# Expert scatter-adds in pairs, with shared tokens folded by a matmul, and gathers six experts ahead

**Profile.** The page is one execution under the profiler, slowest core; times in us unless marked ns, Lnnn a source line. Parts: engine busy times, 40 slices in busy tenths (PEclk is TensorE's granted clock), DMA queues, the critical chain, the costliest instruction groups (busy, mean ns, idle before and its releaser), DMA issues.

```text
span 706.0 us, 14880 instructions
## 1 busy us (share of the span) xinstructions
PE 550.9 (78%) x5252; PEld 437.2 (62%) x5252; DVE 288.1 (41%) x731; ACT 275.2 (39%) x643; POOL 242.9 (34%) x241
## 2 busy tenths in 40 slices
PE   1488699999799877899300698879988888889992
PEld 0235566666567557666200587778878787778991
DVE  4442362644536224777999322222222122222221
ACT  1144375556465443454200143323333333334440
POOL 7565053334221014233100223444434434434532
PEclk9999999999999999999855599999999899999997
DMA  3047326355453563567797167878887788784322
GB/s 100 22 131 210 94 81 159 103 142 124 120 143 86 143 111 79 159 220 229 276 415 290 38 209 227 258 219 249 259 266 239 208 263 261 248 247 90 54 44 23
DMA packets 97388, 120.76 MB, mean 171 GB/s; under 512 B 58688, under 2 KB 79040, under 8 KB 91200
## 3 DMA queue, kind: packets, MB, share of 16 engines
q1 hardware_dynamic: 81920, 90.25, 40.3%
q0 software_dynamic: 15424, 29.90, 17.6%
HBM read 88.66 MB, written 31.46 MB: 170 GB/s over the span
## 4 chain that ended last, share of the span: by engine, by line
PE 33%; DMA 32%; DVE 10%; issue 10%; SPq 6%; POOL 4%; ACT 4%; POOLq 0%; DVEq 0%; ACTq 0%
DMA out<-work,y_t 21%; PE att_ps L779 8%; PE att_ps L614 6%; DMA work<-xn_dram,y_t 5%; PE bank L596 4%; PE bank L652 4%; DMA qkv_dram<-work 3%; DVE y_t L1183 3%; SPq L360 2%; SPq L366 2%; DMA big<-qkv_dram 2%; PE att_ps L716 2%; PE bank L792 2%; PE att_ps L634 1%; PE bank L578 1%
## 5 line engine op out<-in xcount | busy, mean ns | idle before, releaser
L779 PE MATMUL att_ps<-work,big 128*128 128x128 f32 x1536 | 194.2, 282 | 0.0
L779 PEld LDWEIGHTS att_ps<-work,big 128*128 128x128 f32 x1536 | 184.8, 197 | 1.5 <-issue 0.2
L1007 ACT ACTIVATE work<-att_ps,y_t 128x128 f32<-128x128 f32 x384 | 109.4, 368 | 177.6 <-PE att_ps L779 177.6
L551 POOL DMA_INDIRECT out<-work,y_t x48 | 76.0, 1584 | 166.9 <-DMA out<-work,y_t 103.3
L596 PE MATMUL bank<-work 128*128 128x512 f32 x192 | 91.5, 603 | 0.5 <-ACT work L852 0.5
L473 POOL DMA_DIRECT2D qkv_dram<-work x48 | 27.4, 572 | 157.1 <-ACT work L865 102.0
L1267 DVE TENSOR_SCALAR work<-bank,y_t 128x128 f32<-128x128 f32 x96 | 29.2, 346 | 110.4 <-PE bank L792 110.4
L543 POOL DMA_INDIRECT work<-xn_dram,y_t x48 | 47.5, 990 | 69.6 <-DVE y_t L1244 55.3
L634 PE MATMUL att_ps<-big,prob_t 128*32 128x64 f32 x1024 | 53.7, 386 | 5.4 <-ACT prob_t L884 5.4
L634 PEld LDWEIGHTS att_ps<-big,prob_t 128*32 128x32 f32 x1024 | 47.3, 146 | 15.7 <-issue 7.8
L1275 DVE TENSOR_SCALAR work<-bank,y_t 128x256 f32<-128x256 f32 x48 | 23.2, 484 | 80.2 <-PE bank L800 70.7
(11 more groups left out here) (131 smaller groups left out, 620.8 us busy)
## 6 DMA issues: line engine op xcount, KB each, us to landing
big<-W SPq DMA_DIRECT2D x48, 1024.0 KB, 5.2
qkv_dram<-work POOLq DMA_DIRECT2D x48, 256.0 KB, 2.9
big<-qkv_dram SPq DMA_DIRECT2D x192, 64.0 KB, 2.9
big<-W SPq DMA_DIRECT2D x48, 256.0 KB, 6.3
work<-h_dram SPq DMA_DIRECT2D x16, 256.0 KB, 3.0
out<-work SPq DMA_DIRECT2D x16, 256.0 KB, 3.0
xn_dram<-work SPq DMA_DIRECT2D x16, 256.0 KB, 2.2
h_dram<-work POOLq DMA_DIRECT2D x28, 128.0 KB
```

What stands on the lines that cost most here:

```text
L551: pool.indirect_dma_start(out=out, out_offset=bass.IndirectOffsetOnAxis(ap=tok_idx[:, e:e + 1], axis=0), in_=y_sb[:, e % 4, :], in_offset= ...
L779: last = pe.matmul(h_bank[2 * k + half][:, q * P:(q + 1) * P], w1[:, h, ss, mh * P:(mh + 1) * P], xgT[:, k, h * P:(h + 1) * P], start=(h = ...
L1007: last = sc.activation(act[:, k, n, :], h_bank[2 * k + half][:, q * P:(q + 1) * P], ACT.Gelu, bias=b1_sb[:, bass.ds(e * SUB * MH + n, 1)])
```

**Starting point.**

- median of 3 runs: 711.38 us (699.59 to 713.74)
- the profiled execution: 707.83 us, span 706.0 us
- expert stage: about 394 us to the end
- TensorE busy, matmuls: 550.9 us (78%)
- VectorE busy: 288.1 us (41%)
- ScalarE busy: 275.2 us (39%)
- GpSimd busy: 242.9 us (34%)
- mean granted TensorE clock: 0.935 of full speed
- chain that ended last: DMA out<-work,y_t: 21% of the span

**Computes.**

```python
h = A[x] @ B                                     # 4096 tokens of 256 values
h = h + attention(layernorm(h))                  # 16 heads of 16, chunks of sequence
xf = layernorm(h).reshape(-1, 256)               # T = 4096
# the mixture of experts: 48 experts, each picks its own tokens
cap = int(1.5 * T / 48)                          # 128 tokens for each expert
logits = xf @ Wr.T
vals, idx = top_k(logits.T, cap)                 # an expert never picks a token twice
w = softmax(vals, axis=-1)
xg = xf[idx]
hh = gelu(einsum('ecd,esdm->ecsm', xg, W1) + b1[:, None])    # S = 4, D = M = 256
y = einsum('ecsm,esmk->ecsk', hh, W2) + b2[:, None]          # K = 64
y = y.reshape(48, cap, 256) * w[..., None]
out = zeros_like(xf).at[idx.reshape(-1)].add(y.reshape(-1, 256))   # two experts may share a token
return h + out
```

**Change tried.** Experts 2p and 2p + 1 form a pair, and their adds may be in flight together. TensorE and VectorE compare the tokens of the two: `later_rows` lays the second expert's tokens on a diagonal, `spread_rows` brings them to all partitions by a matmul, `same_rows` compares them with the first expert's tokens. `fold` multiplies the resulting 0/1 matrix with the first expert's rows, and the product is added to the second expert's rows. A row of the first expert whose token is also the second's goes to a spare row behind the 4,096 of `out`, so the two adds never write the same row. The first add of a pair waits for all earlier pairs; the second waits for no other add of its own pair. GpSimd now issues the gather of expert e ahead of the add of expert e - 6. The transposes of gathered tokens all go to `bank[0]` now, since `bank[1]` holds the new products.

```diff
             def add_out(e):
+                pair = e // 2
+                if e % 2 == 0:
+                    pool.wait_ge(e_red, pair + 1)
+                    rows = red_idx[:, pair:pair + 1]
+                else:
+                    rows = tok_idx[:, e:e + 1]
                 pool.wait_ge(e_y_sb, e + 1)
-                if e > 0:
-                    pool.wait_ge(e_out, 16 * e)
-                pool.indirect_dma_start(out=out, out_offset=bass.IndirectOffsetOnAxis(ap=tok_idx[:, e:e + 1], axis=0),
+                if pair > 0:
+                    pool.wait_ge(e_out, 16 * 2 * pair)
+                pool.indirect_dma_start(out=out, out_offset=bass.IndirectOffsetOnAxis(ap=rows, axis=0),
                                         in_=y_sb[:, e % 4, :], in_offset=None, compute_op=ALU.add).then_inc(e_out, 16)
 
-            for e in range(NX + 4):
+            ahead = 6
+            for e in range(NX + ahead):
                 if e < NX:
                     fetch(e)
-                if e >= 4:
-                    add_out(e - 4)
+                if e >= ahead:
+                    add_out(e - ahead)
...
             def tokens_transpose(e, k, s):
                 pe.wait_ge(e_xg[s], 16 * ((e - s) // 4 + 1))
-                wait_from_first(pe, e_xgT_sb, e - 1)
+                wait_from_first(pe, e_xgT_sb, e)
                 for h in range(NH2):
-                    last = pe.transpose(bank[k][:, h * P:(h + 1) * P], xg[:, s, h * P:(h + 1) * P], ident[:, :])
+                    last = pe.transpose(bank[0][:, h * P:(h + 1) * P], xg[:, s, h * P:(h + 1) * P], ident[:, :])
                 last.then_inc(e_xgT, 1)
...
+            def spread_rows(e, pair):
+
+                pe.wait_ge(e_diag, pair + 1)
+                wait_from_first(pe, e_y_sb, e - 2)
+                pe.matmul(bank[1][:, 0:P], ones[:, :], diag[:, :], start=True, stop=True).then_inc(e_bc, 1)
+
+            def fold(e, s, matched):
+
+                pe.wait_ge(e_same, matched)
+                pe.wait_ge(e_y_sb, e + 1)
+                pe.matmul(bank[1][:, E:2 * E], same[:, s // 2 % 2, :], y_sb[:, s % 4, :], start=True, stop=True
+                          ).then_inc(e_fold, 1)
...
                 up(e, s % 2, s, 0)
                 if not (first and e < 2):
                     turn(e - 2, s % 2)
+                if s % 2 == 0:
+                    spread_rows(e, (WS // 2) * w_use + s // 2)
+                elif not (first and e < 3):
+                    fold(e - 3, (s - 3) % WS, (WS // 2) * w_use + (s - 1) // 2 + 1)
                 up(e, s % 2, s, 1)
...
+            dve.tensor_tensor(tok_f[:, :], sel_if[:, :], rev_if[:, :], ALU.add).then_inc(c_tok, 1)
+            dve.wait_ge(s_spare, 1)
+            dve.wait_ge(c_tok, 1)
+            dve.tensor_tensor(to_spare[:, :], spare_row[:, :].to_broadcast([P, NX // 2]), tok_f[:, 0:NX:2],
+                              ALU.subtract).then_inc(c_tok, 1)
...
-            def y_out(e, k, s):
+            def y_out(e, k, s, pair):
 
                 dve.wait_ge(e_y, e + 1)
                 if not (isinstance(e, int) and e < 4):
-                    dve.wait_ge(e_out, 16 * (e - 3))
+                    dve.wait_ge(e_out, 16 * 2 * (pair - 1))
                 dve.tensor_scalar(y_sb[:, s, :], bank[2 + k][:, E:2 * E], sel_w[:, bass.ds(e, 1)], None,
-                                  ALU.mult).then_inc(e_y_sb, 1)
+                                  ALU.mult).then_inc(e_y_sb if k == 0 else e_y_w, 1)
+                if k == 1:
+                    dve.wait_ge(e_fold, pair + 1)
+                    dve.wait_ge(e_y_w, pair + 1)
+                    dve.tensor_tensor(y_sb[:, s, :], bank[1][:, E:2 * E], y_sb[:, s, :], ALU.add).then_inc(e_y_sb, 1)
+
+            def later_rows(e):
+
+                dve.tensor_scalar(diag[:, :], ident[:, :], tok_f[:, bass.ds(e + 1, 1)], None, ALU.mult).then_inc(e_diag, 1)
+
+            def same_rows(e, i, k):
+
+                dve.wait_ge(e_bc, i + 1)
+                dve.tensor_scalar(same[:, k, :], bank[1][:, 0:P], tok_f[:, bass.ds(e, 1)], None, ALU.is_equal
+                                  ).then_inc(e_same, 1)
+                dve.wait_ge(e_same, i + 1)
+                dve.tensor_reduce(dup[:, :], same[:, k, :], axis=AX.X, op=ALU.add).then_inc(e_dup, 1)
+                dve.wait_ge(e_dup, i + 1)
+                dve.scalar_tensor_tensor(red_idx[:, bass.ds(i, 1)], dup[:, :], to_spare[:, bass.ds(i, 1)],
+                                         tok_f[:, bass.ds(e, 1)], ALU.mult, ALU.add).then_inc(e_red, 1)
...
-    args.append(nc.dram_tensor("out", (x.size, E), F32, kind="ExternalOutput").ap())
+    args.append(nc.dram_tensor("out", (x.size + P_, E), F32, kind="ExternalOutput").ap())
```

More of the change, by code:

```diff
@@ L182, in tower_kernel @@
         tok_idx = tok_idx.bitcast(I32)
+        tok_f, at = carve(y_flat, at, NX)
+        to_spare, at = carve(y_flat, at, NX // 2)
+        red_idx, at = carve(y_flat, at, NX // 2)
+        red_idx = red_idx.bitcast(I32)
+        spare_row, at = carve(y_flat, at, 1)
         at = 0
@@ L193, in tower_kernel @@
         y_sb = y_sb.rearrange("p (k e) -> p k e", k=4)
+        same, at = carve(work, at, 2 * P)
+        same = same.rearrange("p (k j) -> p k j", k=2)
+        dup, at = carve(work, at, 1)
+        diag, at = carve(work, at, P)
         assert at <= 5760
@@ L300, in tower_kernel @@
         e_out = sem("e_out")
+        s_spare = sem("s_spare")
+        c_tok = sem("c_tok")
+        e_diag = sem("e_diag")
+        e_y_w = sem("e_y_w")
+        e_bc = sem("e_bc")
+        e_same = sem("e_same")
+        e_dup = sem("e_dup")
+        e_red = sem("e_red")
+        e_fold = sem("e_fold")
         block = ctx.enter_context(nc.Block())
@@ L531, in _ @@
                                base=0, pattern=[[0, P]], channel_multiplier=1).then_inc(s_const, 1)
+            pool.iota(spare_row[:, :], pattern=[[0, 1]], base=T, channel_multiplier=1,
+                      allow_small_or_imprecise_dtypes=True).then_inc(s_spare, 1)
             pool.wait_ge(c_done, 1)
@@ L831, in _ @@
             turn(NX - 1, 1)
+            fold(NX - 2, WS - 2, NX // 2)
         @block.scalar
@@ L1254, in _ @@
             dve.wait_ge(c_done, 2)
+            dve.wait_ge(c_tok, 2)
             def xgT_copy(e, k):
@@ L1259, in xgT_copy @@
                 wait_from_first(dve, e_h, 2 * (e - 1))
-                dve.tensor_copy(xgT[:, k, :], bank[k][:, 0:E]).then_inc(e_xgT_sb, 1)
+                dve.tensor_copy(xgT[:, k, :], bank[0][:, 0:E]).then_inc(e_xgT_sb, 1)
             def yT_copy(e, k):
@@ L1283, in _ @@
                 xgT_copy(e + 1, (e + 1) % 2)
+                if e % 2 == 0:
+                    later_rows(e)
                 if e >= 2:
-                    y_out(e - 2, e % 2, (e + 2) % 4)
+                    y_out(e - 2, e % 2, (e + 2) % 4, (e - 2) // 2)
+                if e % 2 == 0:
+                    same_rows(e, e // 2, e // 2 % 2)
             with dve.Fori(2, NX // 4 - 1) as i:
@@ L1290, in _ @@
                     xgT_copy(e + 1, (s + 1) % 2)
-                    y_out(e - 2, s % 2, (s + 2) % 4)
+                    if s % 2 == 0:
+                        later_rows(e)
+                    y_out(e - 2, s % 2, (s + 2) % 4, 2 * i + s // 2 - 1)
+                    if s % 2 == 0:
+                        same_rows(e, 2 * i + s // 2, s // 2)
             for e in range(NX - 4, NX + 2):
@@ L1295, in _ @@
                     xgT_copy(e + 1, (e + 1) % 2)
-                y_out(e - 2, e % 2, (e + 2) % 4)
+                if e < NX and e % 2 == 0:
+                    later_rows(e)
+                y_out(e - 2, e % 2, (e + 2) % 4, (e - 2) // 2)
+                if e < NX and e % 2 == 0:
+                    same_rows(e, e // 2, e // 2 % 2)
 def kernel(x, L0_tok_A, L0_tok_B, L0_attn_Wq, L0_attn_bq, L0_attn_Wk, L0_attn_bk, L0_attn_Wv, L0_attn_bv,
@@ L1328 @@
     args = [nc.dram_tensor(n, a.shape, mybir.dt.from_np(a.dtype), kind="ExternalInput").ap() for n, a in arrays.items()]
-    args.append(nc.dram_tensor("out", (x.size, E), F32, kind="ExternalOutput").ap())
+    args.append(nc.dram_tensor("out", (x.size + P_, E), F32, kind="ExternalOutput").ap())
     tower_kernel(nc, *args)
     r = run_bass_kernel_spmd(nc, [arrays], core_ids=[0])
-    return r.results[0]["out"].reshape(*x.shape, E)
+    return r.results[0]["out"][:x.size].reshape(*x.shape, E)
```

**Effect.** New time over old: 0.965, so faster.

The changed kernel takes 679.28 us (median of 4, 672.86 to 681.43) against 710.21 us for the kernel before in all its runs up to then (median of 4, 699.59 to 713.74). The ratio is 0.965, with a 95% interval of 0.960 to 0.971. In this document a ratio compares only executions within 1.5% of the fastest of their kernel (for the kernel with earlier gathers alone, 3 of 10), while medians count all, and the two kernels that have one part of the change alone were profiled in executions 1.6% and 1.9% above their fastest.

A forecast was written before the change was run, and what follows sets the result against it. Scatter-adds landing one by one were taken to bound the kernel, then TensorE. Gains of 21 us and 3 less the fold, minus 3.4, 0.6 and 2, were put at net about 19, from 711.38 to 692 us, between 681 and 706.

The forecast's parts named there:

- the gathers' lateness: In GpSimd's queue, gathers stand behind waiting adds, so TensorE's weight loads for the transposes waited 42.3 us; the change removes this.
- 6.1 us an expert before: Expert stage before the change: 5.18 us spacing of later transposes, scaled by matmul rates 10.04 / 8.52.
- where 21 was put: From 399 to 639 us, some 39 experts gain 0.55 us each, about 21 us.
- landing median of 4.8 us: Adds in the expert stage before: each starts after the previous landed, median 4.8 us from issue, up to 7.6.
- 5.55 us an expert: Expert stage after the change: TensorE sets the pace, at some 5.55 us.
- 0.35 for the two new matmuls: TensorE's added work: 0.23 us for a 128-column product and 0.47 for the 256-column fold, 0.35 an expert.
- a pair of adds at 9 to 10 us: Saturated pair in flight: 3.2 us issue to issue, 4.8 to 6 to land, 0.8 to restart; 4.5 to 5 an expert.
- Two us were put down for stalls: Some stalls with DMA engines 0.9 busy take back 2 us of the gain.
- The last nine experts: Behind 639 us, where weight loads had ended, the last nine experts lose 0.37 us each, 3.4 us.
- The end of the kernel: At the end two adds overlap instead of following each other, gaining 3 us less the fold.
- 0.6 us for vector operations ahead of the stage: Ahead of the expert stage, vector operations cost 0.6 us.
- The strongest way to the other side: Adds share DMA engines with weight loads: pair takes 13.6 us, 36 experts lose 0.7 each, 736 us; slower by over 2%: 0.08.

**Why the forecast held, and where it was off.**

**The main cause.** In the expert stage two loops with almost the same period held TensorE back, and the change opens both. One is the chain of adds, each issued after the one before had landed. The other is the gather that stood in GpSimd's queue behind an add which had not yet got its rows. Each loop alone is slow because the weight loads keep the DMA engines busy: without the loads behind the first twelve experts neither held TensorE back. With the adds in pairs but gathers 4 ahead the kernel took 707.34 us, 0.998 of the time before (0.994 to 1.002). With gathers 6 ahead but one add at a time it took 708.18 us, 0.989 (0.984 to 0.995). With both it took 679.28 us, 0.965 (0.960 to 0.971). The chain of waits shows the exchange: from 440 to 600 us it ran for 58% through landings of adds and for 16% through landings of gathers before; with the pairs alone for 50% through gathers; with earlier gathers alone for 71% through adds; with both, through TensorE only. The stage, from its first gather to the end of the kernel, went from 311.7 to 282.5 us.

**The step that was wrong in kind.** The forecast took the gathers' lateness for a result of the serial adds ("gathers stand in the same queue behind the waiting adds"). By that, pairs alone should have given about 0.97, and they gave 0.998. The add ahead of the gather need not wait for another add to be late: it waits for its own rows. With gathers 4 ahead the gather for expert e + 5 follows the add of expert e, whose rows are there only about the middle of expert e + 2, and TensorE wants the gathered rows at the start of expert e + 4, one and a half experts later. Measured in the kernel with pairs alone: the rows of one expert were ready at 493.5 us, its add was issued 0.8 us later, the gather behind it at 496.16, and that landed 7.2 us later, 9.9 us in all. TensorE wanted it after 7.9, at 501.4, and stood idle for 2.08 us. With gathers 6 ahead, the gather behind the add of expert e is that for e + 7, used two experts later. The forecast came out on the right side since the change did both things, and that is luck as far as this step goes.

**Before: the pace was undersized.** The forecast took 6.1 us an expert before, from the window from 610 to 639 us alone. From the first `up` at 399.0 us to the one of expert 38 at 639.2 us, 240.2 us, it was 6.32. In the changed kernel the same 38 experts took 210.0 us, 5.53 each, so they gained 0.79 each, 30 us, where 21 was put. This term makes up most of the difference between the forecast gain of 19 us and the 29 us that the stage gained in the traces. The window was one of the faster ones: 247 matmul records in 29 us, against 218 in 29 us from 524 to 553 us:

```profile
524.00:553.00 29.00, 23.13 (x218) 21.51 (x217) 6.40 (x17) 9.12 (x32) 12.89 (x10) 0.95 0.81 261
```

The slower windows also had a lower granted clock, 0.93 to 0.95 in three of them, which a sum of TensorE's idle times leaves out. The landing median of 4.8 us, too, was over all 48 adds; while weights were loaded it was 5.3.

**After: the pace was right.** Forecast 5.55 us an expert, set by TensorE, with 0.35 for the two new matmuls. Measured 5.51 and 0.33, and with both matmuls issued twice a pair took 11.68 us instead of 11.02. That fixes TensorE as the limit now. The margin behind it was not there, though. The forecast put a pair of adds at 9 to 10 us, well under TensorE's 11.1; with the fold left out, pairs of adds followed each other every 11.6 us in the mean and TensorE idled again. The fold's own work is part of why TensorE, and not the adds, sets the pace.

**Stalls, and the experts without weight loads.** Two us were put down for stalls; TensorE had none (207.0 us busy in the 207 us from 399 to 606 us, before 205.4 in 240). The last nine experts, slower by the new matmuls, lost 9 x 0.33 = 3 us, where 3.4 was put. The end of the kernel, from the last expert's first `up`, took 18.4 us instead of 20.4, a gain of 2.0 where 3 less the fold was put. The 0.6 us for vector operations ahead of the stage did not show: from the first gather to the first `up` it took 4.7 us before and 4.8 after. Together 30 - 3 + 2 is 29 us, the 29.2 that the stage gained. The forecast's own terms add up to about 18 us, not to the 19 that it used.

**The strongest way to the other side came close.** It said that two adds in flight would only share the DMA engines and each land in some 9.6 us. Such landings are there: without the fold, second adds of pairs took 8.87 and 10.70 us. In the changed kernel, too, first adds of pairs stood 12.1 and 13.1 us apart, slower than TensorE's 11.02, and then 10.1:

```profile
488.91 1.59 POOL L578 DMA_INDIRECT out<-work,y_t  x1 [5.70 <-DMA out<-work,y_t]
...
501.03 1.59 POOL L578 DMA_INDIRECT out<-work,y_t  x1 [6.04 <-DMA out<-work,y_t]
...
514.09 1.59 POOL L578 DMA_INDIRECT out<-work,y_t  x1 [6.99 <-DMA out<-work,y_t]
...
524.15 1.59 POOL L578 DMA_INDIRECT out<-work,y_t  x1 [3.99 <-DVE work L1332]
```

These are first adds of pairs. Three wait for a landing, the fourth for VectorE again, so the adds had caught up: the four buffers on each side of the experts carried TensorE over the slow pairs. It failed as a forecast since not every landing was that long: from 408.5 to 601.8 us the pairs stood 11.4 us apart in the mean, not 13.6.

**Why the adds and gathers were slow at all.** The weights. The kernel before without the weight loads behind the first twelve experts took 667.32 us in one run, landings of adds fell from 5.3 to 3.8 us in the median and those of gathers from 5.5 to 2.8 (from 399 to 639 us), and TensorE's waits for gathers from 34.3 to 2.0 us. The Trainium skill says in "DMA: Bandwidth & Descriptors", section "Issuing engines are not separate DMA queues", that DMAs issued by different engines run on the same 16 DMA engines and interleave there. The trace agrees: loads issued by the sync engine lengthened landings of DMAs issued by GpSimd.

Whether the adds of different pairs could overlap was not tried. The Trainium skill says in "DMA: Bandwidth & Descriptors", section "Rules for kernel authors", that an accumulating DMA reads its destination and writes it later, and that another write landing in between is lost. No run here shows that.

**What to carry to other kernels.**

When a queue holds both the inputs and the outputs of a pipeline, count for each input how many steps lie between the output ahead of it and its use; an output that waits for its own data delays the input as surely as one that waits for an earlier output. Two loops of nearly equal period hide each other: opening one showed 0.2%, opening the other 1.1%, both 3.5%, so a change that seems to bring nothing may need its partner. Size the pace before over the whole stage, not from the cleanest window.

**What the runs showed of the hardware.**

- An indirect add of 128 rows of 1 KB landed in 3.8 us (3.6 to 4.9) with the DMA engines 0.33 busy, in 5.3 us (up to 7.6) with them 0.77 busy, and, as the second of two in flight with them 0.96 busy, in up to 10.7 us. The spread grows more than the median, and it is the spread that buffers have to carry.
- An idle time can cost TensorE twice. In the kernel with pairs alone, after an idle time of 2.08 us, 16 matmul records took 3.64 us instead of 1.95, with the granted clock at 0.57, near the lower of the two levels. It does not always: behind an idle time of 1.32 us in the same trace they took 2.00 us. In the kernel with earlier gathers alone the granted clock was 0.88 from 496 to 524 us; in the changed kernel, where TensorE never idled, it was 1.00 in every window from 399 to 653 us.
